# GpSimd takes the multiplication with the reciprocals, two of seven additions become accumulating DMAs, and the loop over heads is written out

## The diff under test

Steps 6 and 7 of a head are added to `acc` by two DMAs that accumulate into their target, issued by GpSimd one after the other; the second and the fold are issued while GpSimd is already at the next head. The multiplication with `share` moves from VectorE to GpSimd. The loop over turns becomes a Python loop, so that all 64 heads are written out in every engine's program. (A semaphore `last_added` is new; its declaration is left out below.)

```diff
@@ -230,14 +230,14 @@
         LOGITS = 6
         DOWN0 = (4, 5, 7, LOGITS)
         NF = FF // P
-        ADDS = STEPS - 1
-
-        def attention(engine, head):
+        ADDS = STEPS - 3
+
+        def attention(head):
 
 
             for c in range(GROUP):
                 head(0, c)
-            with engine.Fori(0, NB - 1) as turn:
+            for turn in range(NB - 1):
                 for c in range(GROUP, GROUP + HEADS):
                     head(turn, c)
             for c in range(GROUP, 2 * GROUP):
@@ -251,7 +251,6 @@
 
             return isinstance(turn, int) and turn == NB - 1
 
-        SUMMED = 5
 
         def head_rows(c):
             return slice(DK * (c % 2), DK * (c % 2) + DK)
@@ -376,7 +375,7 @@
             place_max(0, 0)
             for b in range(2, NB):
                 swap_keys(b, 1)
-            attention(sp, head)
+            attention(head)
             for b in range(NB):
                 sp.wait_ge(fo_added, b + 1 + FREE["fo_added"])
                 sp.dma_start(ov[:, TPB * b:TPB * (b + 1), :], x[:, TPB * b:TPB * (b + 1), :]).then_inc(y_out, 16)
@@ -529,10 +528,27 @@
                     nc.gpsimd.tensor_tensor(acc[:, c % 2, :, :], first, pr[:, j, :, :],
                                             ALU.add).then_inc(pool_acc, 1)
 
+            def add_last(turn, c, j):
+
+
+                if j == ADDS + 1:
+                    pool.wait_ge(pool_acc, turn * (HEADS * ADDS) + (c + 1) * ADDS)
+                else:
+                    pool.wait_ge(last_added, turn * (32 * HEADS) + 32 * c + 16)
+                pool.wait_ge(p_ready, turn * (HEADS * STEPS) + c * STEPS + j + 1)
+                pool.dma_start(acc[:, c % 2, :, :], pr[:, j, :, :], accum_op=ALU.add).then_inc(last_added, 16)
+
             def fold(turn, c):
-                pool.wait_ge(pool_acc, turn * (HEADS * ADDS) + (c + 1) * ADDS)
+                pool.wait_ge(last_added, turn * (32 * HEADS) + 32 * (c + 1))
                 nc.gpsimd.tensor_tensor(acc[:, c % 2, 0, :], acc[:, c % 2, 0, :], acc[:, c % 2, 1, :],
                                         ALU.add).then_inc(folded, 1)
+
+            def normalise_pair(group, parity, k):
+
+                pool.wait_ge(share_in, group * 32 + 32)
+                pool.wait_ge(o_added, group * GROUP + 2 * k + 2)
+                nc.gpsimd.tensor_tensor(osum[:, parity, k, :], share[:, k, :], osum[:, parity, k, :],
+                                        ALU.mult).then_inc(normed, 1)
 
             def add_b2(b):
                 pool.wait_ge(xn_ready, 3 * NB + b + 1)
@@ -552,13 +568,19 @@
                 if closing(turn) and 1 <= c % GROUP < NB:
                     rsqrt_rows(4, c % GROUP - 1)
                     shift_rows(c % GROUP - 1)
+                sum_probabilities(turn, c, range(1, 2))
+                if c > 0:
+                    add_last(turn, c - 1, STEPS - 1)
+                sum_probabilities(turn, c, range(2, 4))
+                if c >= GROUP and 2 <= c % GROUP < 2 + PAIRS:
+                    normalise_pair(turn * 2 + c // GROUP - 1, (c // GROUP - 1) % 2, c % GROUP - 2)
+                if c > 0:
+                    fold(turn, c - 1)
+                sum_probabilities(turn, c, range(4, ADDS + 1))
                 if follow(turn, c):
-                    sum_probabilities(turn, c, range(1, ADDS + 1))
-                    fold(turn, c)
-                else:
-                    sum_probabilities(turn, c, range(1, SUMMED + 1))
-
-            attention(pool, head)
+                    add_last(turn, c, STEPS - 2)
+
+            attention(head)
             for b in range(NB - 1):
                 add_b2(b)
             rsqrt_rows(4, NB - 1)
@@ -665,7 +687,10 @@
                 if c > 0:
 
                     act.wait_ge(pv_done, turn * (HEADS * QUADS) + (c - 1) * QUADS + j // 2 + 1)
-                    act.wait_ge(pool_acc, turn * (HEADS * ADDS) + (c - 1) * ADDS + max(1, j))
+                    if j <= ADDS:
+                        act.wait_ge(pool_acc, turn * (HEADS * ADDS) + (c - 1) * ADDS + max(1, j))
+                    else:
+                        act.wait_ge(last_added, turn * (32 * HEADS) + 32 * (c - 1) + 16 * (j - ADDS))
                 nc.scalar.activation(pr[:, j, :, :], ps[:, 2 * (j % 2):2 * (j % 2) + 2, :],
                                      ACT.Exp).then_inc(p_ready, 1)
 
@@ -741,7 +766,7 @@
                                      ACT.Copy).then_inc(v_copied, 1)
             act.wait_ge(kl_ready, NB)
             place_max(0, 0, 1)
-            attention(act, head)
+            attention(head)
             save_output(0, ALL - 1)
 
             def relu(n):
@@ -1066,13 +1091,6 @@
                 dve.wait_ge(den_added, (group + 1) * GROUP)
                 V.reciprocal(rden[:, :], den[:, :]).then_inc(rden_ready, 1)
 
-            def normalise_pair(group, parity, k):
-
-                dve.wait_ge(share_in, group * 32 + 32)
-                dve.wait_ge(o_added, group * GROUP + 2 * k + 2)
-                V.tensor_tensor(osum[:, parity, k, :], share[:, k, :], osum[:, parity, k, :],
-                                ALU.mult).then_inc(normed, 1)
-
             def add_group(group, parity, qb):
 
                 dve.wait_ge(tp_psum, group + 1)
@@ -1102,8 +1120,6 @@
                     row_max(turn, c + 1)
                 if after > 1:
                     pair_max(turn, c + 2, 0)
-                if c >= GROUP and 2 <= i < 2 + PAIRS:
-                    normalise_pair(earlier_group, parity, i - 2)
                 if c >= GROUP and i == GROUP - 1:
                     add_group(earlier_group, parity, turn + (c // GROUP - 1) // 2)
                 if after > 1:
@@ -1137,7 +1153,7 @@
             pair_max(0, 1, 2)
             pair_max(0, 1, 3)
             dve.wait_ge(bo_added, 1)
-            attention(dve, head)
+            attention(head)
 
             last_group = ALL // GROUP - 1
 
@@ -1587,7 +1603,7 @@
             pe.wait_ge(ql_ready, 2)
             for i in range(4):
                 max_pair(0, 1, i)
-            attention(pe, head)
+            attention(head)
             last_group = ALL // GROUP - 1
 
             def ffn_up(n):
@@ -1624,11 +1640,11 @@
 
             weigh_values(0, ALL - 1, QUADS - 1)
             pe.wait_ge(p_ready, ALL * STEPS)
-            pe.wait_ge(pool_acc, (ALL - 1) * ADDS + SUMMED)
+            pe.wait_ge(pool_acc, (ALL - 1) * ADDS + ADDS)
             pe.wait_ge(wo_added, last_group + FREE["wo_added"])
             pe.wait_ge(den_added, ALL - 1)
             sum_columns(ALL - 1, [acc[:, (ALL - 1) % 2, a, :] for a in range(2)]
-                        + [pr[:, j, a, :] for j in range(SUMMED + 1, STEPS) for a in range(2)])
+                        + [pr[:, j, a, :] for j in range(ADDS + 1, STEPS) for a in range(2)])
             ffn_up(0)
             spread_reciprocals(0)
             spread_reciprocals(1)
```

More of the change, by code:

```diff
@@ L195, in build @@
          share_in, spread, shifted, normed, pj_psum, ot_ready, tp_psum, wo_added, b2_added, ff_psum, ff_ready,
-         fo_psum, fo_added, y_out, wq_scaled, placed, keys_swapped) = (sem(n) for n in """
+         fo_psum, fo_added, y_out, wq_scaled, placed, keys_swapped, last_added) = (sem(n) for n in """
             w_first w_in consts pool_step dve_step xn_ready xnT_psum xnT_ready var_ready rstd_ready ab_exp
@@ L204, in build @@
             den_psum den_added rden_ready rden_out share_in spread shifted normed pj_psum ot_ready tp_psum wo_added
-            b2_added ff_psum ff_ready fo_psum fo_added y_out wq_scaled placed keys_swapped""".split())
+            b2_added ff_psum ff_ready fo_psum fo_added y_out wq_scaled placed keys_swapped last_added""".split())
         x_in = [sem(f"x_in{b}") for b in range(NB)]
```

## What the kernel has to compute

```python
def _L1_attn_ref(x, Wq, bq, Wk, bk, Wv, bv, Wo, bo):
    D_MODEL, H, DK, DV = (128, 16, 64, 64)
    B, S, _ = x.shape
    q = (x @ Wq + bq).reshape(B, S, H, DK)
    k = x @ Wk + bk
    v = x @ Wv + bv
    scores = jnp.einsum('bshd,btd->bhst', q, k) / np.sqrt(DK).astype(x.dtype)
    w = jax.nn.softmax(scores, axis=-1)
    out = jnp.einsum('bhst,btd->bshd', w, v).reshape(B, S, H * DV)
    return out @ Wo + bo
```

## Where the time went without the edit

| | before |
|---|---|
| median of three runs | 1704.1 us |
| profiled execution | 1714.35 us |
| its span | 1712.6 us |
| busy TensorE / VectorE / ScalarE / GpSimd | 1551.2 / 1106.5 / 950.9 / 1334.2 us |
| share of the DMA engines used in 900 to 1300 us | 0.17 |
| granted TensorE clock, 497 to 1640 us | 1.00 of full speed |

### Profiler output for the unedited kernel

The page is one execution under the profiler, slowest core; times in us unless marked ns, Lnnn a source line. Parts: engine busy times, 40 slices in busy tenths (PEclk is TensorE's granted clock), DMA queues, the critical chain, the costliest instruction groups (busy, mean ns, idle before and its releaser), DMA issues.

```text
span 1712.6 us, 31797 instructions
## 1 busy us (share of the span) xinstructions
PE 1551.2 (91%) x11432; PEld 700.0 (41%) x11432; DVE 1106.5 (65%) x1610; ACT 950.9 (56%) x1149; POOL 1334.2 (78%) x703
## 2 busy tenths in 40 slices
PE   3899998999799999999998899999899998999988
PEld 2798875666223322332332233233223322333336
DVE  6995556556766667666756676676666667677712
ACT  4000103223477676667766776676677676677752
POOL 5894232111499999999999999999899999999991
PEclk8999998999799999999999999999999999999999
DMA  2101110000101121111112111201211121111100
GB/s 79 38 22 29 40 42 10 19 25 6 28 13 13 16 38 18 16 16 38 13 13 43 13 16 17 41 14 13 40 14 16 17 41 15 15 28 24 16 4 25
DMA packets 61099, 40.54 MB, mean 24 GB/s; under 512 B 28720, under 2 KB 56080, under 8 KB 60944
## 3 DMA queue, kind: packets, MB, share of 16 engines
q1 hardware_dynamic: 60512, 38.30, 13.3%
q10 hardware_dynamic: 432, 0.21, 0.1%
HBM read 25.19 MB, written 4.37 MB: 17 GB/s over the span
## 4 chain that ended last, share of the span: by engine, by line
PE 47%; DVE 22%; DMA 19%; issue 6%; ACT 4%; POOL 1%; DVEq 0%; SPq 0%; ACTq 0%; POOLq 0%
PE ps L1448 14%; DMA minus_max<-maxima 11%; DVE cmax L1032 10%; DMA maxima<-m 8%; PE ps L1389 5%; PE ps L1435 4%; PE ps L1311 3%; DVE qlow L1045 3%; ACT ps L679 3%; DVE osum L1053 2%; PE ps L1261 2%; PE ps L1203 2%; PE ps L1482 2%; PE ps L1468 1%; PE ps L1318 1%
## 5 line engine op out<-in xcount | busy, mean ns | idle before, releaser
L529 POOL TENSOR_TENSOR acc<-acc,pr 128x1024 f32<-128x1024 f32 x382 | 909.3, 2380 | 62.2 <-ACT pr L669 27.5
L1032 DVE TENSOR_REDUCE cmax<-ps 128x1 f32<-128x1024 f32 x512 | 626.3, 1224 | 332.4 <-PE ps L1435 328.1
L669 ACT ACTIVATE pr<-ps 128x1024 f32<-128x1024 f32 x512 | 499.2, 1021 | 221.2 <-PE ps L1411 208.8
L1448 PE MATMUL ps<-pr,vt 128*64 128x512 f32 x2048 | 495.9, 604 | 22.8 <-DVE osum L1053 15.4
L679 ACT ACTIVATE ps<-minus_max 128x1024 f32<-128x1024 f16 x256 | 263.1, 1028 | 134.7 <-DMA minus_max<-maxima 127.9
L1389 PE MATMUL ps<-qhh,khl 64*128 64x512 f16 x1024 | 307.4, 378 | 31.4 <-ACT ps L679 25.2
L1389 PE MATMUL ps<-qhh,klh 64*128 64x512 f16 x1024 | 303.2, 378 | 0.0
L1435 PE MATMUL ps<-khh,qhh 64*128 64x512 f16 x1024 | 205.8, 397 | 33.5 <-DVE cmax L1032 33.0
L1448 PEld LDWEIGHTS ps<-pr,vt 128*64 128x64 f32 x2048 | 127.0, 136 | 252.4 <-issue 176.8
L1389 PE MATMUL ps<-qlow,klh 64*128 64x512 f16 x512 | 193.5, 378 | 0.0
L1389 PE MATMUL ps<-qlow,khl 64*128 64x512 f16 x512 | 193.5, 378 | 0.0
(11 more groups left out here) (183 smaller groups left out, 1919.1 us busy)
## 6 DMA issues: line engine op xcount, KB each, us to landing
minus_max<-maxima SPq DMA_DIRECT2D x64, 128.0 KB, 4.3
share<-inverses SPq DMA_DIRECT2D x14, 512.0 KB, 5.9
qhh<-qhh SPq DMA_DIRECT2D x64, 64.0 KB, 1.9
qlow<-qlow SPq DMA_DIRECT2D x64, 64.0 KB, 1.9
scratch<-ukk SPq DMA_DIRECT2D x32, 96.0 KB, 2.0
sub<-scratch SPq DMA_DIRECT2D x64, 48.0 KB, 1.9
ew<-in_ew SPq DMA_DIRECT2D x24, 128.0 KB, 2.2
x<-in_x SPq DMA_DIRECT2D x4, 256.0 KB, 5.1
```

The source lines that it names most:

```text
L529: nc.gpsimd.tensor_tensor(acc[:, c % 2, :, :], first, pr[:, j, :, :], ALU.add).then_inc(pool_acc, 1)
L669: nc.scalar.activation(pr[:, j, :, :], ps[:, 2 * (j % 2):2 * (j % 2) + 2, :], ACT.Exp).then_inc(p_ready, 1)
L1032: V.tensor_reduce(cmax[:, c % 2, i // 2, i % 2:i % 2 + 1], ps[:, at:at + 2, :].rearrange("p b c -> p (b c)"), AX.X, ALU.max).then_inc(mx_f ...
L1448: last = mm(ps[DK * a:DK * (a + 1), OB, :], vt[:, t, :], pr[:, t // 2, a, :], start=(t < 2), stop=(t >= KT - 2))
```

## Timing with the edit

The kernel now needs 1.0% more time.

| | before | after |
|---|---|---|
| median of the timed runs | 1700.6 us (4 runs) | 1718.36 us (4 runs, 1712.84 to 1722.57) |
| ratio | | 1.010, 95% interval 1.0076 to 1.0124 |
| profiled execution / its span | 1714.35 / 1712.6 us | 1716.63 / 1714.9 us |
| busy TensorE / VectorE / ScalarE / GpSimd | 1551.2 / 1106.5 / 950.9 / 1334.2 us | 1565.1 / 1063.5 / 952.1 / 1169.5 us |
| DMA engines used, 900 to 1300 us | 0.17 | 0.44 |

The change made the kernel 1.0% slower, clear of the noise of its runs. The two spans can't be set against each other for that: the profiled execution of before took 14 us longer than its timed runs.

The account below looks back on a forecast made before the run. It took the loop of TensorE, VectorE and maxima DMAs as the main bound, with GpSimd almost full. Sum: 1704 - 10 (GpSimd freed) - 8 (heads written out) + 6 (DMA traffic) = 1692 us, 8 times in 10 between 1672 and 1780.

Parts of the forecast that it names:

- The traffic costs the maxima DMAs about 0.1 us a head, 6 us: Row-maxima DMAs: traffic of the accumulating DMAs was expected to delay them about 0.1 us a head, adding 6 us.
- Freeing GpSimd has little to give: GpSimd's additions: two fewer a head, 4.7 us, of which about 10 us over 64 heads were put on the path.
- The two loops: TensorE, VectorE and maxima DMAs, against GpSimd's additions and ScalarE's exponentials: said to run at nearly the same pace, 19.2 us a head.
- Writing the heads out gives 6 to 9 us: Turn of the loop: two TensorE gaps of about 3 us go; 6 to 9 us for three turns, 8 in the sum.
- D just fits: Two accumulating DMAs in series with fold and two additions: 2D + 6.1 us under 19.2, so D up to 6.5 us.
- the rival that had it take 8 us in every head: Accumulating DMA also reads its target: series 22.1 us a head, about 1887 us; chance of any slowdown over 0.5% 0.35.
- VectorE's multiplication is not on the path: Multiplication moved from VectorE to GpSimd: said to be off the path of the maxima, giving nearly nothing.

## Afterwards

### Why the prediction was wrong

**The main cause.** The kernel became 1.0% slower (1718.36 us against 1700.6) because two kinds of large DMA meet once in 8 heads. When the reciprocals are shared out (two halves of `share`, 512 KB each) an accumulating DMA of 512 KB is under way; all 16 DMA engines are full, and the 1 KB of row maxima queued behind `share` lands after 5.0 to 6.9 us instead of some 4. TensorE then waits 1.0 to 3.9 us for them and works on at about half its clock. That head takes 24.6 us in the mean instead of 19.3, seven times, 37 us; the other heads and the end of the kernel give back some 20 us of it. With the accumulating DMAs left out in just the first head of each group of 8, GpSimd adding there itself, the clock stayed full in all seven heads and the kernel took 1674.61 us, 0.9878 of the kernel before measured beside it instead of 1.0100. That one head turns a gain of 1.2% into a loss of 1.0%.

**"The traffic costs the maxima DMAs about 0.1 us a head, 6 us."** This step failed, and it turned the sign. For the 57 heads without `share` it was about right: the maxima landed in 3.1 us in the median, in two traces of the kernel before in 3.2 and 3.0. But an average over heads was the wrong way to count: seven heads became 37 us longer and 55 together 13 us shorter. What was needed lay at hand: the trace of the kernel before has `share` as transfers of 512 KB, the source shows that it is issued ahead of maxima in the same queue, and an accumulating DMA comes twice in every head. Even before the change these seven heads' maxima took 3.9 to 4.8 us in the trace that the prediction was read from. The price in clock wasn't in the sum at all: 2.3 us for the same matmuls in one such head (6.22 us against 3.96).

**"Freeing GpSimd has little to give", 10 us.** Wrong in size. ScalarE's waits for GpSimd (7.4 us) were taken as its whole worth. The two loops run at nearly equal pace: the trace that the prediction was read from had GpSimd waiting 28.2 us for exponentials, a second one of the same kernel 8.8. How much lies on the path they don't tell. With all heads written out and all seven additions on GpSimd the kernel took 1709.27 us; with two of them as DMAs in seven heads of eight, and the multiplication on GpSimd, 1674.61 us beside it: 35 us, the place of the multiplication included.

**"Writing the heads out gives 6 to 9 us."** Wrong as a single number. Written out on all engines and nothing else changed, it cost 0.81%; on GpSimd alone it cost 0.37%; on all but GpSimd it gave 0.35%, 6 us, which is the term that was forecast. A GpSimd that is full pays for its slower pace written out, 2.50 us an addition where many heads of the loop have 2.43. Together these two terms were put at 18 us; without the meeting of the DMAs they gave 1.2%, some 21 us. That was near by luck: one was 14 us of loss and the other 35 us of gain. The changed kernel has GpSimd waiting 135.4 us, so there it should not pay; that is argued from the waits, as accumulating DMAs under GpSimd's loop were not tried.

**"D just fits."** Right. D is the time of one accumulating DMA, which had to stay under 6.5 us so that two of them, the fold and two additions fit into a head. It lands in 4.6 us in the median, so the rival that had it take 8 us in every head didn't happen. The Trainium skill, DMA: Bandwidth & Descriptors, Anatomy of one DMA, gives a fit of 2.0 us plus the bytes over 436e3; for 524,288 bytes that is an estimate of 3.2 us. The runs show 4.5 us at best for the accumulating form, and 10.5 at worst where it meets `share`, so the measurement decides.

**"VectorE's multiplication is not on the path."** Not contradicted: with it put back on VectorE the ratio was 1.0072 (1.0043 to 1.0101), against 1.0100 (1.0076 to 1.0124) of the changed kernel, and the heads in which the reciprocals go out stayed at 24.1 us. Whether it costs a little on GpSimd, up to some 5 us, stays open.

The order of the queue alone is not the remedy: with the reciprocals shared out one head later, behind that head's maxima, the kernel took 1688.49 us (0.9962 of the kernel before beside it, against 0.9878 with the DMAs of that head left out), as the accumulating DMA beside `share` then took 8.7 to 10.8 us and GpSimd waited 3.7 to 5.9 us for it, seven times. The Trainium skill, DMA: Bandwidth & Descriptors, SWDGE vs HWDGE vs iDMA, says that the two kinds of DMA feed different queues inside each DMA engine and that the engine takes them in turn. These runs agree in so far as either side's transfer was stretched by the other's, `share` from 5.9 to 7.7 us in the median, the accumulating DMA beside it from 4.6 us to between 7.7 and 10.5.

### What to carry to other kernels

Before work goes to DMAs that repeat in every step, look for the rarer large transfer that they will meet and for the small urgent one queued behind it; price that step alone and not the average, with the clock that a TensorE gap costs. When two engines run at nearly the same pace, the waits between them say little about what relieving one is worth; a second trace of the same kernel can shift them by 20 us. A change in three parts wants each part alone: here one part cost, one gained, and one head in eight decided.

### What the runs showed of the hardware

- Accumulating DMAs of 512 KB within on-chip memory landed in 4.5 us at best and 4.6 in the median, those issued beside `share` in 7.7 to 10.5 us, and issuing one kept GpSimd 0.88 us.
- The two halves of `share`, 512 KB each, with one accumulating DMA of 512 KB fill the 16 DMA engines (share 1.02, 215 GB/s), and 1 KB queued behind `share` then took 5.0 to 6.9 us; behind `share` alone it took 3.1 to 4.8 in the two traces of the kernel before, and in heads without `share` some 3.
- After TensorE waited 3.9 us for the maxima the granted clock was 0.56 to 0.59 for about 7 us; in the kernel before it waited 0.7 us there and the clock stayed at 1.00. In the changed kernel the clock fell in all seven such heads, after waits of 1.0 to 3.9 us for the maxima (where it was 1.0, TensorE had waited 1.8 us for the fold as well). With the multiplication back on VectorE, and with the loop put back on all engines but GpSimd, it stayed at 1.00 in one head each, after waits of 1.2 and 1.9 us, and that head took 21.6 and 21.0 us where the six others took 23.8 to 26.1.
- GpSimd additions that follow one another took 2.50 us from start to start in written-out code and 2.43 us in many heads of a loop, with the same 2.36 us for the addition itself. Why, no run here tells.
